# Two-layer graph network on one core: adjacency loads of 16 KB a partition in place of 8 KB, after the preparation

### What does this kernel compute?

```python
# x: 4096 x 256 f32, adj: 4096 x 4096 int32 (0 or 1, about 0.2% ones)
Wh = x @ W.T
norms = norm(Wh, axis=1)
sim = Wh @ Wh.T / (norms * norms.T + 1e-8)
alpha = softmax(where((adj > 0) | eye(N), sim, -inf), axis=1)
x = layernorm(x + alpha @ Wh)

mask = adj > 0
agg = mask @ x / maximum(sum(mask, axis=1), 1)
out = concat([x @ W_self + b_self, agg @ W_nb + b_nb]) @ W_comb + b_comb
x = layernorm(x + relu(out))
```

### Which lines change?

Half tiles are now released to the schedule in pairs: `halves_until` is rounded down to an even number, so both halves of a row tile have their signs taken in one unit. Once both are signed, one transfer brings the next row tile into both halves of the buffer, 16 KB a partition and 2 MB in all. The preparation and the first tile behind it are still loaded by halves.

```diff
 def halves_until(n):
     s, u = divmod(n, UPS)
-    return PROLOGUE + sum(ROW_HALVES[:s]) + (ROW_HALVES[s] * u // UPS if s < NS else 0)
+    return 2 * ((PROLOGUE + sum(ROW_HALVES[:s]) + (ROW_HALVES[s] * u // UPS if s < NS else 0)) // 2)
...
+        whole_ready = sem("adj_whole_ready")
...
+            def next_whole(tile):
+
+                sp.wait_ge(signed, half(tile, 1))
+                sp.dma_start(adj_in[:, :, :].rearrange("p r n -> p (r n)"),
+                             adj[ds((tile + 1) * P, P), :]).then_inc(whole_ready, 16)
...
             def traffic(s, c):
...
-                    for tile, r in halves_packed(s, c, k):
+                    for tile in tiles_finished(s, c, k):
                         if tile < NT - 1:
-                            next_adj(tile, r)
+                            next_whole(tile)
                     for tile in tiles_finished(s, c, k):
                         move_words(tile)
...
             def take_signs(tile, r):
 
-                act.wait_ge(adj_ready[r], 16 * (tile + 1))
+                if tile > SUB:
+                    act.wait_ge(whole_ready, 16 * (tile - SUB))
+                else:
+                    act.wait_ge(adj_ready[r], 16 * (tile + 1))
```

### What does the profiler show before the change?

How to read it: one execution, slowest core, us unless ns; L and a number is a source line. 1 busy time by engine, 2 the same in 40 slices (tenths; PEclk the granted TensorE clock), 3 DMA queues, 4 the chain that set the end, 5 groups by cost and what they waited for, 6 DMA issues and landing times.

```text
span 870.6 us, 15066 instructions
## 1 busy us (share of the span) xinstructions
PE 833.4 (96%) x5830; PEld 577.7 (66%) x5830; DVE 617.4 (71%) x1721; ACT 339.0 (39%) x427; POOL 30.3 (3%) x44
## 2 busy tenths in 40 slices
PE   6889899999999999999999879899999999999996
PEld 5776666767767777777777667786455555555585
DVE  3789867877797797798777687798454554454465
ACT  4899756766765665555444332122000000000000
POOL 1110000000000000000000000000000000000000
PEclk9999999999999999999999999999999999999999
DMA  8854999989989999999999999790211011011000
GB/s 306 260 187 139 261 335 332 254 232 262 271 243 270 284 266 251 274 238 248 249 224 251 228 206 198 152 152 8 49 49 25 28 40 31 27 35 37 25 26 25
DMA packets 243719, 151.87 MB, mean 174 GB/s; under 512 B 159808, under 2 KB 235456, under 8 KB 235456
## 3 DMA queue, kind: packets, MB, share of 16 engines
q1 hardware_dynamic: 243376, 150.65, 68.0%
q10 hardware_dynamic: 272, 0.26, 0.1%
HBM read 76.94 MB, written 35.91 MB: 130 GB/s over the span
## 4 chain that ended last, share of the span: by engine, by line
issue 89%; DVE 4%; PE 3%; ACT 2%; POOL 1%; DMA 1%; POOLq 0%; DVEq 0%; ACTq 0%
PE ps L511 2%; PE ps L500 1%; DVE values L1044 1%; DVE mask L967 1%; ACT square_junk L766 1%; ACT similar L775 1%; DVE mask L962 1%; DMA Ph<-in_L_gnn_W_dram 1%; PE ps L525 0%; ACT edges L785 0%; DVE exps_split L1074 0%; DVE Ph L1102 0%; POOL rstd L473 0%; DVE Pl L1102 0%; DVE mask L996 0%
## 5 line engine op out<-in xcount | busy, mean ns | idle before, releaser
L626 PE MATMUL ps<-values,Ph 128*128 128x257 f16 x1024 | 279.1, 273 | 12.5 <-DVE Pl L1102 7.4
L628 PE MATMUL ps<-values,Ph 128*128 128x256 f16 x1024 | 280.0, 273 | 0.0
L630 PE MATMUL ps<-values,Pl 128*128 128x257 f16 x1024 | 278.3, 272 | 0.0
L673 PE MATMUL ps<-mask,values 128*128 128x512 f16 x896 | 195.7, 379 | 0.4 <-DVE mask L996 0.4
L583 PE MATMUL ps<-similar 128*128 128x512 f16 (+2 forms) x864 | 188.0, 366 | 2.5 <-DVE exps_split L1074 2.5
L996 DVE TENSOR_SCALAR mask<-words 128x512 uint16<-128x512 uint16 (+1 forms) x544 | 127.8, 279 | 54.3 <-PE ps L673 46.3
L673 PEld LDWEIGHTS ps<-mask,values 128*128 128x128 f16 x896 | 87.6, 98 | 103.6 <-DVE mask L996 0.9
L823 ACT ACTIVATE ps<-ps,exp_bias 128x1024 f32<-128x1024 f32 (+5 forms) x80 | 76.2, 953 | 155.6 <-PE ps L583 155.6
L583 PEld LDWEIGHTS ps<-similar 128*128 128x128 f16 x864 | 82.9, 98 | 80.0 <-DVE exps_split L1074 3.0
L785 ACT ACTIVATE edges<-adj_in,minus_half 128x2048 uint8<-128x2048 int32 x64 | 128.6, 2010 | 11.1 <-DMA adj_in<-in_adj_dram 10.9
L1074 DVE TENSOR_TENSOR exps_split<-ps,exps_split 128x1024 f16<-128x1024 f32 (+5 forms) x80 | 84.3, 1054 | 58.3 <-ACT exps_split L834 58.1
(11 more groups left out here) (113 smaller groups left out, 569.8 us busy)
## 6 DMA issues: line engine op xcount, KB each, us to landing
adj_in<-in_adj_dram SPq DMA_DIRECT2D x64, 1024.0 KB, 6.1
kept_exps<-exps_split SPq DMA_DIRECT2D x112, 256.0 KB, 3.7
X<-in_x_dram SPq DMA_DIRECT2D x4, 1024.0 KB, 8.4
out_dram<-similar SPq DMA_DIRECT2D x7, 512.0 KB, 2.9
mirror_in<-kept_exps SPq DMA_TRANSPOSE x130, 4.2
exps_split<-in_x_dram SPq DMA_DIRECT2D x4, 512.0 KB, 4.7
mirror_in<-in_x_dram SPq DMA_DIRECT2D x4, 512.0 KB, 4.9
kept_exps<-exps_split SPq DMA_DIRECT2D x6, 192.0 KB, 2.7
```

Of the source, the lines that this page charges most:

```text
L626: nc.tensor.matmul(out_ps[:, t, 0:D + 1], hi, row[:, 0:D + 1], start=first and kk == 0, stop=False, skip_group_check=True)
L628: nc.tensor.matmul(out_ps[:, t, 0:D], hi, row[:, LOW:LOW + D], start=False, stop=False, skip_group_check=True)
L630: last = nc.tensor.matmul(out_ps[:, t, 0:D + 1], lo, row[:, 0:D + 1], start=False, stop=end and kk == 1, skip_group_check=True)
L673: last = nc.tensor.matmul(ps[:, k, :], x1s[:, ds(jb, 1), at:at + P].rearrange("p o n -> p (o n)"), mask16[:, b, :], start=first and b == 0 ...
```

### What were the times without the change?

| | |
|---|---|
| time before, median of 3 (lowest to highest) | 875.11 us (874.8 to 878.43) |
| profiled execution: time, span | 872.44 us, 870.6 us |
| busy: PE, PEld | 833.4 us (96%), 577.7 us (66%) |
| busy: DVE, ACT | 617.4 us (71%), 339.0 us (39%) |
| transfers | 151.87 MB, 243719 packets, mean 174 GB/s |
| granted TensorE clock | 0.996 |

### What did the forecast say?

PE was taken to set the pace early, with the change acting only through late waits for mirrored exponentials. The sum was 875.1 - 0.5 + 2.5, or 877 us, with a range of 870.5 to 884.

### What happened to the run time?

Change in run time: +3.2%.

The changed kernel takes 903.45 us (900.51 to 904.27) against 875.64 us: a ratio of 1.0319, 95% interval [1.0291, 1.0348]. That is 28 us slower and far outside the range of the prediction. One execution of a later kernel, the one that loads from ScalarE's queue, fell in a slower state of the chip (937.6 us at a granted clock of 0.969) and is left out of its time.

A forecast was written before the change was run, and what follows sets the result against it.

The forecast's parts named there:

- The change acts on the time only through the late stretch: Between 400 and 560 us, where PE stops about 12.5 us; earlier PE is busy throughout while DVE and ACT have room.
- Two signs in a row: a delay of 2 us is absorbed, 0 us.: On ACT, paired signs hold about 4 us instead of 2; similarities running two units ahead absorb it, 0 us.
- A 2 MB load lands in 9 to 11 us, so ScalarE hardly waits for it.: Adjacency load between tiles: 9 to 11 us, estimated from 6.1 us for 1 MB, against three or more units.
- Transfers behind a 2 MB load come up to 4 us later, 0 to 1 us of PE time each, 2.5 us in all.: Late stretch: mirror transfers and stored exponentials delayed behind some eight 2 MB loads, partly offset by quieter gaps; +2.5 us.

The follow-up runs named there:

- Packing a unit later: Pairing alone with 1 MB loads, but VectorE packs a tile and SyncE moves its words one unit after its signs; 894.05 us, ratio 1.0236.
- old schedule with loads together: Kernel before, signs of a half tile still one or two units apart, but both 1 MB loads issued together after both signs; 896.78 us, ratio 1.026.

### Why the prediction failed

**The main cause.** The adjacency loads share transfer engines that had no room left, and the change makes loads come later and together. Before, two halves took turns: while one had its signs taken, the other's 1 MB was moving, and from 100 to 400 us an adjacency load was in flight for 222 us and the DMA share was 0.98 to 1.08. The change frees both halves at once, so the adjacency has nothing in flight until both signs are taken, and then 2 MB come in one burst: a load is in flight for 154 us and the share is 0.85 to 0.90. ScalarE's waits for stored exponentials rise from 17.1 to 52.8 us in these 300 us, and PE, which never stopped there, stops for 19.6 us, 10.9 us behind ScalarE's copy of the sums and 8.7 us behind exponentials. The number that shows that the bytes are the cause: with three quarters of the adjacency bytes left out, the changed kernel takes 859.1 us and the kernel before 858.5 us, so of the 28 us 0.6 us remains, less than can be resolved. All signs and waits of the pairing were still there. Most of the loss comes with taking the signs in pairs (895.4 us with that alone), a further 11 us with holding the load back until both are taken.

**"The change acts on the time only through the late stretch" (400 to 560 us).** This is the step that failed. PE was at 100% from 100 to 400 us, and that was read as room on everything else. But the DMA share from 200 to 300 us was 1.00 beside PE's 100%: both were full, and a disturbance of the transfers had no room to be made up in. About 26 of the 30 us by which the profiled spans differ are lost in the matmuls that the kernel before had done by 400 us. In the late stretch, where the whole cost was put, PE stops no longer than before (12.4 us from 400 to 600 us, 12.5 before); the same matmuls take about 4 us more there, and the clock fell to its lower level three times in it.

**"Two signs in a row: a delay of 2 us is absorbed, 0 us."** It holds while the transfers have room: with a quarter of the bytes PE does not stop at all from 100 to 400 us. With all bytes it does not hold. With signs of a quarter of the columns the changed kernel takes 892.2 us in place of 903.5 us. The estimate counted only the units that PE runs ahead. It left out that the next load starts behind the second sign, and that at the start of a tile row PE waits for ScalarE's copy of the sums, which stands behind a store.

**"A 2 MB load lands in 9 to 11 us, so ScalarE hardly waits for it."** The landing was well estimated, if a little high: 8.6 us median. The conclusion was not: ScalarE waited 23.6 us for the adjacency (10.9 before), up to 7.5 us at a time, 17.4 us of it from 400 to 600 us. Its visits are not evenly spaced in time; that it reaches the next tile early where units need little or no similarity work is how the code reads and was not tested.

**"Transfers behind a 2 MB load come up to 4 us later, 0 to 1 us of PE time each, 2.5 us in all."** That stores wait behind a load was right in part, its size and place were not: from 100 to 400 us the median landing of a store is no longer than before (3.2 us against 3.9), and the longest is (11.0 us against 7.7). It was counted for eight late loads only; 27 whole loads are issued, 19 of them before 400 us. The burst does not need the 2 MB transfer: with the pairing alone and 1 MB loads the kernel takes 895.4 us, 21 us lost. Two 1 MB loads after both signs give 906.4 us, and the interval of their ratio overlaps that of the one 2 MB load. Moving the load to ScalarE's queue gave 913.1 us.

**A term that was missing.** After a stop of 5.24 us the granted clock fell to its lower level, and the matmuls ran at 0.21 us in place of 0.11 us for 3 us. Between 100 and 600 us it fell so five times, and never in the kernel before; over the span PE is busy 10.8 us more for the same work, about a third of the 30 us by which the profiled spans differ.

**What larger transfers bring.** The Trainium skill ("DMA: Bandwidth & Descriptors", "Rules for kernel authors") advises to coalesce many small transfers into one large one. At 1 and 2 MB these runs show no gain from it: 2 MB landed in 8.6 us as one transfer and in 8.7 us as two issued one behind the other. The packets of the main queue did take less time (its share times the span fell from 592 to 573 us), but with the two 1 MB transfers it fell as much, to 572 us, so the size of a transfer is not the reason.

**What stays open.** Why the pairing costs its 21 us while the transfers are full. Pulling the loads a unit apart (894.8 us) brought the time with a load in flight back to 225 us and shortened the waits for stored exponentials, but lengthened those for the adjacency from 11.5 to 57.0 us, and the time stayed. So the time without a load and the burst are not shown to be the cause; a late second half may have taken their place, or the cause may be another. Packing a unit later (894.1 us) shows that the packing is not it. A second full-size buffer, which would keep a whole tile in flight beside the one in use, was not tried.

### What carries over to other kernels?

Where PE and the transfer engines are both full, count a change of buffering first by what it does to when transfers start: here two halves that were loaded in turn kept the engines busy, and one whole buffer that had to be free first did not, and the larger transfer gave nothing in return. Read the DMA share in the same row as PE's busy time before calling PE the only limit. A small stop of PE costs more than itself if the clock falls behind it.

### What was unexpected?

- Once a stop of 5.24 us had passed, the lower clock level lasted 3 us (matmuls 0.21 us apart), and such stops took the mean granted clock of the span from 0.996 to 0.985.
- A second queue did not help. With the 2 MB load issued by ScalarE, the adjacency waits fell to 5.2 us and the waits for stored exponentials rose to 101.3 us, 12.6 us at the longest, more than half of them from 400 to 600 us, where the stores issued within 3 us of a load took 9 to 11 us to land.
- Three quite different disturbances (pairing alone, pairing with loads a unit apart, old schedule with loads together) gave ratios of 1.024, 1.024 and 1.026, with different waits in front: 61.7 us for stores, 57.0 us for the adjacency, and 87.5 us for the adjacency.
